# A two-layer graph attention kernel: straight-line units, q/k biases added at the eviction, two residual buffers, PV in one group

### What does this kernel compute?

```python
h = relu(layernorm(x))                       # x: 16 x 512 x 256, float32
x = x + layer0(h, adj)                       # masked attention, 8 heads of 32, then o @ w_proj + b_proj = o,
                                             # and o + layernorm(o) * gamma + beta
h = relu(layernorm(x))
x = x + layer1(h, adj)
# layer1: q = h @ Wq + bq, k = h @ Wk + bk, v = h @ Wv + bv, per head
# scores = q k^T / sqrt(32) + (1 - adj) * -1e9;  attn = softmax(scores);  out = (attn v) @ Wo + bo
```

### What does the change do?

The two loops become straight-line code, and every semaphore wait is against a constant; VectorE no longer counts its tiles in a register. The four heads of a PV product run as one group over all four key tiles (16 matmuls) where there were two groups of 8, at one place in the step. The bias matmul of layer 1 goes; the bias is added by the two instructions that evict the projection. The scale of the weights is 16 instead of 256, and it stays in q and k: the exponential, the negated maxima and the row of ones undo it. The residual has two buffers, used in turn. Several places in the step move, and LAID_BY gives TensorE 15 mask tiles in a unit of layer 0 (16 before) and 11 in one of layer 1 (10 before). The eviction of the layer 0 row sums goes from ScalarE to VectorE.

```diff
-W_SCALE = 256.0
+W_SCALE = 16.0
+S_SCALE = W_SCALE * W_SCALE
-MASKED = -1.0e9 * ROOT
+MASKED = -1.0e9 * ROOT * S_SCALE
-CONSTS = 16 * 15
-QK_AT = ((2, 2), (2, 3), (3, 0), (3, 1), (3, 3), (4, 1), (4, 2), (4, 3))
+CONSTS = 16 * 9
+QK_AT = ((2, 2), (2, 3), (3, 0), (3, 2), (3, 3), (4, 1), (4, 2), (4, 3))
-QK_LOW_AT = ((3, 1), (4, 0), (4, 2), (5, 1))
+QK_LOW_AT = ((3, 0), (4, 0), (4, 2), (5, 1))
-ODD_PV_AT = ((0, 1), (1, 0))
-EVEN_PV_AT = ((5, 1), (6, 1))
+ODD_PV_AT = ((0, 3),)
+EVEN_PV_AT = ((6, 1),)
-OUT_AT = ((6, 3), (7, 1), (7, 2), (7, 3))
-CENTRE_AT = ((6, 2), (7, 1), (7, 1), (7, 2))
-UNIT_AT = ((6, 1), (6, 1), (6, 2), (6, 2))
-LAST_UNIT_AT = ((4, 2), (4, 2), (4, 3), (4, 3))
-SCALE_AT = ((6, 1), (6, 3))
+OUT_AT = ((6, 3), (7, 0), (7, 2), (7, 3))
+CENTRE_AT = ((6, 2), (7, 0), (7, 3), (7, 3))
+UNIT_AT = ((6, 0), (6, 0), (6, 0), (6, 0))
+SCALE_AT = ((6, 1), (6, 2))
-V_EVICT_AT = ((5, 2), (6, 0))
+V_EVICT_AT = ((6, 0), (6, 1))
-TURN_LOW_AT = ((0, 1), (1, 2))
-ODD_MAX_AT = (0, 3)
-ODD_NEGATE_AT = (1, 0)
-EVEN_MAX_AT = (6, 1)
+TURN_LOW_AT = ((0, 1), (1, 3))
+ODD_MAX_AT = (0, 2)
+ODD_NEGATE_AT = (0, 2)
+EVEN_MAX_AT = (6, 2)
-RECIPROCALS_AT = (3, 1)
+RECIPROCALS_AT = (3, 2)
-RESULT_STATS_AT = ((0, 2), (0, 3))
-RESULT_MOMENTS_AT = (1, 2)
+RESULT_STATS_AT = ((0, 2), (1, 2))
+RESULT_MOMENTS_AT = (1, 3)
-SUMS_BY_VECTOR = (0, 1)
+SUMS_BY_VECTOR = (1, 1)
-LAID_BY = ('TSSSTSSSTSTSSTTSTTSSTTSTSSSTTTTT', 'SSSTSSSTSSSTSTSSTTSTSSSTSSSTSSST', 'SSSTTTTTTTTTTTTTTTTTTTTTTTTTTTTT')
-POOL_CONSTS = 10
+LAID_BY = ('TSSSTSSSSTSTTSSTTSTSSSTSSTSTTTTT', 'SSSTSSSSSSTTSSTSTSTTSSSTSSTSSSTT', 'SSSTTTTTTTTTTTTTTTTTTTTTTTTTTTTT')
+POOL_CONSTS = 9
...
 def need(engine, semaphore, value):
-    if not isinstance(value, int) or value > 0:
+    if value > 0:
         engine.wait_ge(semaphore, value)
-def run_steps(engine, step, change=14):
-    for t in range(-1, 2):
-        step(Step(t))
-    with engine.Fori(1, change // 2) as i:
-        step(Step(0, i, 0))
-        step(Step(1, i, 0))
-    for t in range(change, 18):
-        step(Step(t))
-    with engine.Fori(9, 14) as i:
-        step(Step(0, i, 1))
-        step(Step(1, i, 1))
-    for t in range(28, UNITS + 1):
+def run_steps(step):
+
+    for t in range(-1, UNITS + 1):
         step(Step(t))
...
             def load_residual(t):
-                need(sp, stored, t.count(16, -1))
+                n = t.parity(-1)
+                need(sp, stored[n], 16 * (t.unit(-1) // 2))
                 b = t.unit(-1) - BATCH * t.layer(-1)
                 src = x1 if t.layer(-1) else x
-                sp.dma_start(x_res[:], tokens(src, b)).then_inc(res_loaded, 16)
+                sp.dma_start(x_res[n][:], tokens(src, b)).then_inc(res_loaded[n], 16)
             def store_result(t, d):
                 need(sp, result_done, t.count(1, d + 1))
                 b = t.unit(d) - BATCH * t.layer(d)
                 dst = out if t.layer(d) else x1
-                sp.dma_start(tokens(dst, b), x_res[:]).then_inc(stored, 16)
+                sp.dma_start(tokens(dst, b), x_res[t.parity(d)][:]).then_inc(stored[t.parity(d)], 16)
             def step(t):
                 if t.has(3):
...
                     need(sp, neg_max_done, t.count(2, 1))
                     place_max(t, 0, 1)
-                if t.has(-1) and t.layer(-1) and t.layer(-2):
+                if t.has(-1) and t.layer(-1):
                     load_residual(t)
                 if t.has(-1):
                     turn_sums(t)
-                change = t.has(-1) and t.layer(-1) and t.layer(-2) == 0
-                if change:
-                    store_result(t, -2)
-                    load_residual(t)
                 if t.has(2):
                     need(sp, qk_lo_done, t.count(4, 3))
...
                         bias_residual(t, -2)
                         need(pool, proj_done, t.count(2, -1))
                         need(pool, res_biased, t.count(2, -1))
-                        pool.tensor_tensor(x_res[:], x_res[:], proj[:], ALU.add).then_inc(res_added, 1)
+                        both = x_res[t.parity(-2)]
+                        pool.tensor_tensor(both[:], both[:], proj[:], ALU.add).then_inc(res_added, 1)
                     if s == 3 and t.has(-2) and t.layer(-2) == 0:
                         need(pool, o_moments_done, t.count(4, -1))
...
                 for j in range(PAIRS):
                     need(act, pair_stacked[j], t.count(STACK_DMAS, 2))
-                nc.scalar.activation(high(m), work[m % 2][:], ACT.Copy, scale=1.0 / W_SCALE).then_inc(qk_hi_done, 1)
+                if t.layer(2):
+                    op = nc.scalar.activation(high(m), work[m % 2][:], ACT.Identity, bias=bias_qk[:, m:m + 1])
+                else:
+                    op = nc.scalar.activation(high(m), work[m % 2][:], ACT.Copy)
+                op.then_inc(qk_hi_done, 1)
             def unit_of(t, n):
...
                             need(act, score_k_ready, t.count(32, 0, 4 * s + q + 1))
                             if q == 0:
-                                need(act, pv_done, t.count(4, -1, 2 * (s // 4 + 1)))
+                                need(act, pv_done, t.count(2, -1, s // 4 + 1))
                                 need(act, half_done, t.count(8, -1, s + 1))
                             nc.scalar.activation(prob[:, s, q, :], score_k[(4 * s + q) % K_BANKS][:], ACT.Exp,
-                                                 scale=1.0 / ROOT).then_inc(prob_done, 1)
+                                                 scale=1.0 / (ROOT * S_SCALE)).then_inc(prob_done, 1)
                         n = 4 * s + q + K_BANKS
                         if n < 32 and t.has(0):
                             lay_mask(t, n)
...
                     need(dve, max_turned, t.count(2, 0, s // 4 + 1))
-                dve.reg_add(tiles_asked, tiles_asked, 1)
                 dve.wait_ge(mask_made, 1)
-                dve.wait_ge(score_q_ready, tiles_asked)
+                need(dve, score_q_ready, t.count(32, 1, 4 * s + q + 1))
                 nc.vector.tensor_tensor_reduce(out=unused[:, q % 2, :], in0=score_q[q % 2][:], in1=mask_q[:, q, :],
                                                scale=1.0, scalar=-3.0e38, op0=ALU.add, op1=ALU.max,
                                                accum_out=row_max[:, s, q:q + 1]).then_inc(max_done, 1)
...
                     for j in range(PAIRS):
                         need(dve, pair_stacked[j], t.count(STACK_DMAS, 2))
-                    nc.vector.scalar_tensor_tensor(low(m), work[m % 2][:], 1.0 / W_SCALE, high(m),
-                                                   ALU.mult, ALU.subtract).then_inc(qk_lo_done, 1)
+                    bias = bias_qk[:, m:m + 1] if t.layer(2) else 0.0
+                    nc.vector.scalar_tensor_tensor(low(m), work[m % 2][:], bias, high(m),
+                                                   ALU.add, ALU.subtract).then_inc(qk_lo_done, 1)
                 if at == NORMALISE_AT[0] and t.has(-1):
                     normalise(t, -1, 0)
                 if at == STATS_AT[0] and t.has(3):
...
                                  k_stack[t.parity(1)][0:STACK, s, :], start=True, stop=True
                                  ).then_inc(score_q_ready, 1)
-            def times_v(t, d, g, part):
-                if part == 0:
-                    need(pe, prob_done, t.count(32, d, 16 * (g + 1)))
-                    need(pe, v_done, t.count(2, d + 1))
-                    need(pe, raw_done, t.count(2, d, g))
-                for k in (2 * part, 2 * part + 1):
+            def times_v(t, d, g):
+
+                need(pe, prob_done, t.count(32, d, 16 * (g + 1)))
+                need(pe, v_done, t.count(2, d + 1))
+                need(pe, raw_done, t.count(2, d, g))
+                for k in range(TILES):
                     for j in range(4):
                         h = 4 * g + j
                         last = nc.tensor.matmul(pv[HEAD * j:HEAD * (j + 1), :], v[t.parity(d)][:, k, HEAD * h:HEAD * (h + 1)],
...
                 terms = qk_terms(t)
                 for n in range(3 * part, 3 * part + 3):
                     w, ht, k = terms[n]
-                    biased = n == 5 and t.layer(2) == 1
                     last = nc.tensor.matmul(work[m % 2][:], w[:, k, PARTS * m:PARTS * (m + 1)], ht[:, k, :],
-                                            start=(n == 0), stop=(n == 5 and not biased))
-                    if biased:
-                        last = nc.tensor.matmul(work[m % 2][:], bias_rows[:, PARTS * m:PARTS * (m + 1)], ones_h[:],
-                                                start=False, stop=True)
+                                            start=(n == 0), stop=(n == 5))
                 if part == 1:
                     last.then_inc(qk_ready, 1)
...
```

More of the change, by code:

```diff
@@ L93, with __init__ @@
 class Step:
-    def __init__(self, c, i=None, layers=None):
-        self.c, self.i, self.layers = c, i, layers
+    def __init__(self, c):
+        self.c = c
     def has(self, d):
```

(83 more changed lines are left out.)

14 lines of the change are left out of this document (4 added, 10 removed).

### What does the profiler show before the change?

One profiled execution on the slowest core, in us unless ns is written; L12 is line 12 of the kernel. 1 busy time (PEld: TensorE's weight loads), 2 busy tenths in 40 slices (PEclk: granted clock), 3 DMA queues, 4 the chain that ended last, 5 costly groups with the idle time before them and its releaser, 6 DMA issues.

```text
span 1416.7 us, 29865 instructions
## 1 busy us (share of the span) xinstructions
PE 1322.8 (93%) x7562; PEld 587.7 (41%) x7562; DVE 1087.3 (77%) x3013; ACT 1152.2 (81%) x2142; POOL 1153.9 (81%) x798
## 2 busy tenths in 40 slices
PE   4899999999999999999999899999999999999974
PEld 1334444444434444444444344444444444444322
DVE  4877888888878788888888877777877777777741
ACT  2388888888878788888889789898998989998850
POOL 4188798989989899899999888788887878898770
PEclk9899999999999999999999999999999999999997
DMA  6222232342332332232333143333233333322111
GB/s 178 75 61 78 61 98 77 96 105 77 77 94 82 91 105 82 73 94 84 91 106 101 42 123 93 96 105 90 79 89 95 83 91 104 105 77 65 58 46 61
DMA packets 104593, 123.62 MB, mean 87 GB/s; under 512 B 20512, under 2 KB 70688, under 8 KB 104480
## 3 DMA queue, kind: packets, MB, share of 16 engines
q1 hardware_dynamic: 104480, 122.47, 31.9%
HBM read 54.01 MB, written 17.30 MB: 50 GB/s over the span
## 4 chain that ended last, share of the span: by engine, by line
PE 74%; issue 8%; DVE 5%; ACT 5%; POOL 4%; DMA 1%; SPq 1%; DVEq 0%; ACTq 0%; POOLq 0%
PE pv L900 15%; PE score_k L876 14%; PE score_q L886 13%; PE work L936 10%; PE work L951 5%; PE score_k L875 5%; PE work L967 4%; PE work L913 4%; ACT prob L630 3%; PE work L920 2%; POOL half_sum L508 2%; DVE unused L689 1%; POOL prob_sum L512 1%; DVE x_res L742 1%; PE work L959 1%
## 5 line engine op out<-in xcount | busy, mean ns | idle before, releaser
L689 DVE CUSTOM_DVE_ANT_0 unused<-score_q,mask_q 128x512 bf16<-128x512 f32 x1024 | 683.9, 685 | 244.8 <-PE score_q L886 215.1
L630 ACT ACTIVATE prob<-score_k 128x512 f32<-128x512 f32 x1024 | 582.8, 590 | 127.2 <-PE score_k L876 126.1
L508 POOL TENSOR_TENSOR half_sum<-prob 128x1024 f32<-128x1024 f32 x252 | 600.8, 2384 | 61.9 <-ACT prob L630 39.7
L512 POOL TENSOR_TENSOR prob_sum<-half_sum 128x512 f32<-128x512 f32 x252 | 337.2, 1338 | 107.1 <-PE work L913 89.8
L876 PE MATMUL score_k<-stack 97*128 97x512 f16 x1024 | 392.6, 384 | 17.1 <-ACT score_k L605 12.8
L886 PE MATMUL score_q<-stack 96*128 96x512 f16 x1024 | 392.7, 384 | 16.9 <-DVE row_max L689 15.4
L605 ACT ACTIVATE score_k<-mask_k 128x512 f32<-128x512 bf16 x589 | 351.6, 600 | 17.7
L900 PE MATMUL pv<-prob,v 128*32 128x512 f32 x2048 | 253.3, 614 | 2.8 <-DVE x_res L720 2.8
L876 PEld LDWEIGHTS score_k<-stack 97*128 97x128 f16 x1024 | 99.6, 97 | 212.3 <-issue 99.3
L875 PE MATMUL score_k<-mask_k,ident_b 128*128 128x512 bf16 x435 | 165.8, 381 | 2.8 <-ACT prob L630 2.6
L886 PEld LDWEIGHTS score_q<-stack 96*128 96x128 f16 x1024 | 100.9, 98 | 130.1 <-DVE row_max L689 47.3
(11 more groups left out here) (90 smaller groups left out, 1366.6 us busy)
## 6 DMA issues: line engine op xcount, KB each, us to landing
stack<-qk_parts SPq DMA_DIRECT2D x384, 128.0 KB, 2.4
x_in<-x SPq DMA_DIRECT2D x32, 512.0 KB, 5.9
recip<-recip_rows SPq DMA_DIRECT2D x64, 256.0 KB
x_res<-x SPq DMA_DIRECT2D x32, 512.0 KB, 3.9
x<-x_res SPq DMA_DIRECT2D x16, 512.0 KB, 3.0
out<-x_res SPq DMA_DIRECT2D x16, 512.0 KB, 3.2
prob<-w_qkv SPq DMA_DIRECT2D x2, 768.0 KB, 7.2
prob<-adj SPq DMA_DIRECT2D x1, 1024.0 KB, 7.7
```

Of the source, the lines that this page charges most:

```text
L508: pool.tensor_tensor(half_sum[:], prob[:, h, 0:2, :], prob[:, h, 2:4, :], ALU.add).then_inc(half_done, 1)
L512: pool.tensor_tensor(prob_sum[:, h, :], half_sum[:, 0, :], half_sum[:, 1, :], ALU.add).then_inc(sum_done, 1)
L630: nc.scalar.activation(prob[:, s, q, :], score_k[(4 * s + q) % K_BANKS][:], ACT.Exp, scale=1.0 / ROOT).then_inc(prob_done, 1)
L689: nc.vector.tensor_tensor_reduce(out=unused[:, q % 2, :], in0=score_q[q % 2][:], in1=mask_q[:, q, :], scale=1.0, scalar=-3.0e38, op0=ALU.a ...
```

### How long did it take before?

| | |
|---|---|
| time, median of 3 (lowest to highest) | 1419.09 us (1417.48 to 1419.35) |
| profiled execution: time; span | 1418.46 us; 1416.7 us |
| TensorE matmul busy | 1322.8 us, 93% |
| ScalarE busy | 1152.2 us, 81% |
| GpSimd busy | 1153.9 us, 81% |
| VectorE busy | 1087.3 us, 77% |
| TensorE busy from 400 to 600 us (layer 0); from 1000 to 1200 us (layer 1) | 194.50 us; 196.31 us |
| ScalarE busy in the same stretches | 168.05 us; 180.21 us |
| GpSimd busy in the same stretches | 176.70 us; 165.28 us |
| granted TensorE clock over the span | 0.98 |

### Faster or slower?

Run time stayed within half a per cent, up by 0.48%.

The kernel after takes 1425.15 us (median of 6 runs, 1422.31 to 1426.75), the one before, on the same chip, 1417.78 us (1417.14 to 1419.35). The ratio is 1.0048, with a 95% interval of 1.0035 to 1.0061: slower by half a per cent, where 1385 us had been forecast. The profiled execution has a span of 1422.7 us.

What follows compares the result with a forecast made beforehand. The prediction took TensorE to bound the kernel in both layers. Savings of 14 (bias), 13 (PV switches), 0 (masks) and 12 us (loops) make 39, with 5 back for the long PV group: 1419 - 39 + 5 = 1385 us, range 1368 to 1404.

Steps and rivals of the forecast that it cites:

- The bias matmul: First term, on TensorE: the bias matmul runs 64 times at 0.22 us, so 14 us go.
- the second residual buffer: Taken, with the moved mask tile, as slack outside TensorE and given nothing.
- The switches of PV: Second term: 0.2 us of each PV group is the switch into and out of narrow tiles; 64 groups fewer, 13 us go.
- The loops: Fourth term: straight-line code ends most of VectorE's 27.6 us issue waits and TensorE's 15.4 us row-maxima waits; 12 us go.
- The masks and the moved places: Third term, masks: one fewer in 16 units, one more in 16, zero; the moved mask tile also gets nothing.
- The one long group: Counter-term: in the 3.7 us PV group ScalarE and VectorE run dry and must catch up; 5 us back, a guess.
- the way to the other side: ScalarE cannot make up 0.8 us lost in each of 64 groups, GpSimd waits: 51 us back, 1431 us; slower 0.05.

### Why was the prediction wrong?

The main cause of the measured outcome is that the PV matmuls (the exponentials times v) of four heads were merged into one group at one late place. The kernel after takes 1425.15 us; the same kernel with PV split again into two groups of 8, at its old places, takes 1389.91 us, 2.6% of the time of before less. The rest of the change made the kernel faster by 2.1%.

**The bias matmul: right in kind, below its size.** The prediction let 64 matmuls of 0.22 us go, 14 us. With straight-line code in both, the kernel with the bias in the evictions and the second residual buffer is 15 us faster than the one without them (1385.26 against 1400.54 us). By the periods, 0.6 us of each unit of layer 1 (a unit is one batch element in one layer, 32 in all) is the bias's, some 10 us; 4.2 us come where layer 0 goes over to layer 1, which takes 45.0 instead of 49.2 us. Whether those 4 us are the second residual buffer's, which the prediction had given nothing, stays open: no run changed the buffer alone, and TensorE worked there at the lower level of its clock for 4.9 us without the two and for 2.9 us with them (granted 0.51 and 0.57), which by an estimate is worth 1.0 us of the 4.2.

**The switches of PV: right.** The prediction put 0.2 us on a switch into and out of the narrow tiles, 13 us for 64 of them. In the kernel after, from the matmul of score_q (scores by query) in front of the group to that of score_k (scores by key) behind it are 3.88 us (437.62 to 441.50), without that score_q 3.66, where two groups of before took 2 x 1.95 us: 0.24 us a switch, 15 us in all. The Trainium skill, TensorEngine Tiling (Array Packing), Key Properties, says that a change of the tiling mode drains TensorE; the traces agree that it costs, with 0.09 us of the 0.24 in front of a group of narrow tiles and 0.15 us behind it.

**The loops: right in mechanism, too small.** The prediction took 12 us for the turns of the two loops, somewhat less than the 15.4 us for which TensorE's score_q was seen to wait for VectorE's row maxima. The kernel before with only its loops written out takes 1400.54 us against 1420.72 us, so it was 20 us. The 11 stops of VectorE that the prediction took for the turns are nine, of 2.8 to 3.5 us, one at each jump back of a loop, and two of 0.2 us elsewhere. Of the recorded wait only 10.6 us went, since 4.8 us stand in the first 70 us of the run, in front of the loops. The rest stood in no such row: the first 0.16 us of each wait are hidden under the matmul before it, two more quarters behind each turn lost 0.3 us together, and in three of the turns TensorE's clock fell to its lower level, where a PV group took 3.1 to 3.3 us instead of 1.92, some 1.5 us a turn.

**The masks and the moved places: a small term that depends on PV.** They were set to zero. By the two kernels that differ in them alone they are worth some 4.5 us to the worse with PV split (1389.91 against 1385.26 us), and by the ratios some 13.5 us with PV in one group.

**The one long group: the step that failed.** The prediction reasoned that ScalarE and VectorE run dry in a PV group of 3.7 us, and put 5 us on it, a guess. It was 37 us net, and with the 15 us of switches that it saved some 50 us, ten times as much. The prediction did name this as the way to the other side, at 51 us and 1431 us, and gave it one chance in twenty. It looked for it at ScalarE, which is the busiest engine beside TensorE in layer 1. The runs showed VectorE: the recorded wait of score_q for the row maxima is 32.6 us with PV in one group and 5.5 us with it in two. That the size came near the 51 us is luck, since the mechanism was another.

What it had not seen is what PV does for the order of the work. A place (s,q) is quarter q of slot s, in a step of 8 slots with 4 quarters each; each quarter holds one score_q tile, of which VectorE takes the row maxima. There are two banks for them, so TensorE can be ahead of VectorE by two tiles and no more. Over a unit it has slack for VectorE, but not in each quarter. The matmuls that feed no score bank are where VectorE catches up, and before, a half of PV stood in each of four stretches that need it, at (0,1), (1,0), (5,1) and (6,1). Moved to (0,3) and (6,1) whole, PV leaves TensorE waiting in the other stretches:

- In front of the groups VectorE has other work between its maxima and falls behind: TensorE waits 0.60 us at (0,2) in layer 0, and 0.27 us in layer 0 and 0.95 us in layer 1 at (6,0). With PV split and nothing but its place late, these waits are the same; with a PV group at (0,1) and (5,1), whole or half, they are gone. With less work for VectorE at (5,1) and (6,0) those at (6,0) shrink to nothing and 0.40 us.
- Behind the groups TensorE waits 0.41 us at (1,2), and in layer 0 0.26 us at (7,1). Quarters (1,0) to (1,2) now hold nothing but score matmuls; TensorE is through one in 0.44 us, and VectorE needs 0.61 us for a tile (430.02 to 430.63 us in the kernel after). The wait is gone wherever half of PV stands at (1,0), even directly behind the first half.

That is 1.4 to 1.5 us in each of 32 units. VectorE's idle time of 2.5 us in the long group looks like the cause of the wait behind it and is not: with halves at (0,3) and (1,2) it stood for 0.8 us, and the wait at (1,2) was still 0.40 us. What merging does is to leave two pieces for four stretches. Split in halves that start at the late places, the kernel stays at 1426 to 1430 us, for (0,1) and (5,1) are bare; whole at the early places it takes 1451 us: (1,0) is bare and TensorE loses 0.78 us at (1,1), and in layer 0 another 0.58 us at (7,3) and 1.3 us at (6,2), where it waits for ScalarE; why ScalarE is late there was not tested.

VectorE also loses time to GpSimd. In the kernel after, the product with gamma:

```profile
427.13 2.36 DVE L713 TENSOR_TENSOR proj<-proj,gamma_b 128x512 f32<-128x512 f32 x1
```

and on GpSimd at that time:

```profile
426.58 2.35 POOL L484 TENSOR_TENSOR half_sum<-prob 128x1024 f32<-128x1024 f32 x1
```

The same instruction takes 0.68 us elsewhere (425.05 in the kernel before); here it ends 0.56 us after GpSimd does. The Trainium skill, SBUF — State Buffer, section on the two separate sides, says that a VectorE operation with two SBUF inputs and a GpSimd operation hold a shared port pair by turns, each for its whole length. The trace agrees: 2.36 us is what was left of GpSimd's 2.35 us, 1.80 us, and 0.56 us of the operation itself. This does not explain the difference between the kernels, though: with PV split the same product takes 2.10 us at the same point of the step, and that kernel is the fast one.

### What carries over to other kernels?

When several engines work through the same few banks, the pieces of the leading engine's other work are what the followers catch up in. Before merging or moving two of them, look in the timeline at each stretch where one stands: without it, the followers may be behind with other work there, or the leader may be faster per tile than they are, and both come back as waits. Idle time of a follower inside a long piece is no proof that the length costs; a run with short pieces at the same place settles it. The fixed cost of a group (here 0.24 us) is small beside the waits (1.4 to 1.5 us a unit). And with recorded waits of a pipelined engine, measure start to start: the rows show only what is longer than the overlap.

### What did the runs show of the hardware?

A turn of a hardware loop is not free on VectorE: at nine jumps back it stood for issue 2.8 to 3.5 us with its input ready, and writing the loops out gave 20 us. The long straight-line program had no such stops: every unit inside took 41.1 and 40.3 us, turn after turn.

A stall can cost TensorE's clock as well: in three of the turns the granted clock fell to its lower level for 3.4 us, after waits of 0.6 and 1.4 us in the 7 us before. In the other turns of layer 0 it did not, after the same waits.

A VectorE operation on two SBUF inputs can be held until one of GpSimd ends, even when it is small: a product of 8 columns, 0.15 us at its shortest, took 1.45 us and ended 0.03 us after GpSimd's did.
